# Expert rows gathered by slot from token order, instead of scattered by token into slot order

**Trace summary.** The page is one execution under the profiler, slowest core; times in us unless marked ns, Lnnn a source line. Parts: engine busy times, 40 slices in busy tenths (PEclk is TensorE's granted clock), DMA queues, the critical chain, the costliest instruction groups (busy, mean ns, idle before and its releaser), DMA issues.

```text
span 1760.8 us, 29143 instructions
## 1 busy us (share of the span) xinstructions
PE 1485.6 (84%) x8458; PEld 688.8 (39%) x8458; DVE 1251.1 (71%) x2830; ACT 940.1 (53%) x1851; POOL 437.7 (25%) x299
## 2 busy tenths in 40 slices
PE   6757575779999999999605847999999999889998
PEld 2222222433344434333405722334333344266665
DVE  8699999558888888883431156888888888144444
ACT  4743333144777777778402332677777777642121
POOL 6489899111101001101043070001100011100000
PEclk9888799976999999999657955899999999979999
DMA  2112223022211211210341242211211111000001
GB/s 78 39 60 74 81 68 114 24 77 51 56 43 41 54 41 41 55 28 15 101 146 57 59 90 78 56 43 42 55 41 41 51 37 36 1 19 18 18 18 33
DMA packets 67252, 91.56 MB, mean 52 GB/s; under 512 B 13912, under 2 KB 49952, under 8 KB 67040
## 3 DMA queue, kind: packets, MB, share of 16 engines
q1 hardware_dynamic: 65136, 86.52, 17.3%
q0 software_dynamic: 2048, 4.20, 1.2%
HBM read 74.36 MB, written 16.32 MB: 52 GB/s over the span
## 4 chain that ended last, share of the span: by engine, by line
PE 69%; DVE 18%; ACT 6%; POOL 4%; issue 2%; DMA 1%; DVEq 0%; SPq 0%; POOLq 0%; ACTq 0%
PE psum_a L1148 16%; PE psum_a L1129 15%; PE psum_b L1117 13%; DVE arena L589 6%; DVE arena L556 4%; PE psum_a L1874 4%; PE psum_b L1874 4%; PE psum_a L309 2%; PE psum_b L1883 2%; ACT psum_a L480 2%; PE psum_a L1883 2%; POOL expert_inputs L1633 2%; PE psum_a L1132 2%; DVE extra L1392 1%; ACT arena L1301 1%
## 5 line engine op out<-in xcount | busy, mean ns | idle before, releaser
L1301 ACT ACTIVATE arena<-psum_a 128x512 f32<-128x512 f32 (+3 forms) x1280 | 594.0, 538 | 136.5 <-PE psum_a L1129 72.0
L1392 DVE TENSOR_REDUCE extra<-psum_b 128x1 f32<-128x512 f32 x768 | 488.0, 684 | 59.4 <-PE psum_b L1117 51.0
L1129 PE MATMUL psum_a<-arena 75*128 75x512 bf16 (+3 forms) x1280 | 417.0, 353 | 3.2 <-ACT arena L1301 1.8
L1117 PE MATMUL psum_b<-arena 72*128 72x512 bf16 (+2 forms) x1234 | 399.9, 362 | 3.3 <-DVE extra L1392 2.3
L1148 PE MATMUL psum_a<-arena,extra 128*32 128x512 f32 (+5 forms) x2944 | 312.5, 508 | 1.8 <-ACT arena L1301 1.4
L1389 DVE CUSTOM_DVE_ANT_0 extra<-psum_b,mask_q 128x128 bf16<-128x128 f32 (+3 forms) x512 | 224.9, 487 | 41.7 <-PE psum_b L1117 28.1
L1129 PEld LDWEIGHTS psum_a<-arena 75*128 75x128 bf16 x1280 | 119.1, 98 | 280.5 <-ACT arena L1301 206.7
L294 POOL TENSOR_TENSOR arena<-arena,extra 128x1024 f32<-128x1024 f32 x48 | 170.8, 3573 | 40.9 <-DVE arena L589 28.8
L1000 POOL TENSOR_TENSOR arena<-arena 128x512 f32<-128x512 f32 x64 | 81.5, 1273 | 399.0 <-ACT arena L1292 268.1
L1117 PEld LDWEIGHTS psum_b<-arena 72*128 72x128 bf16 x1234 | 114.3, 99 | 104.8 <-DVE extra L1392 13.6
L1148 PEld LDWEIGHTS psum_a<-arena,extra 128*32 128x32 f32 x2944 | 82.2, 108 | 119.6 <-ACT arena L1301 51.2
(11 more groups left out here) (309 smaller groups left out, 1717.6 us busy)
## 6 DMA issues: line engine op xcount, KB each, us to landing
arena<-q_parts SPq DMA_DIRECT2D x186, 96.0 KB
arena<-k_parts SPq DMA_DIRECT2D x186, 96.0 KB
extra<-c_rows SPq DMA_DIRECT2D x32, 512.0 KB, 3.6
arena<-in_L_ffn_fc_w_dram SPq DMA_DIRECT2D x32, 256.0 KB, 6.2
k_parts<-arena SPq DMA_DIRECT2D x40, 128.0 KB, 2.4
q_parts<-arena SPq DMA_DIRECT2D x24, 128.0 KB, 2.4
arena<-in_L_ffn_w_dram SPq DMA_DIRECT2D x24, 128.0 KB, 2.1
expert_inputs<-zeros SPq DMA_DIRECT2D x4, 512.0 KB, 6.1
```

What stands on the lines that cost most here:

```text
L1117: m = e.matmul(ps[:, at:at + width], s.mq[0:ROWS, b, i * P:(i + 1) * P], s.mk[0:ROWS, b, c * CW:c * CW + width], start=True, stop=True)
L1129: m = e.matmul(score_bank(p)[:, at:at + width], s.ek[0:ROWS + 3, b, j * P:(j + 1) * P], s.eq[0:ROWS + 3, b, (c + 1) * CW - width:(c + 1) * ...
L1301: m = e.activation(probabilities(s, b, kind, quad, k, width), score_bank(p)[:, at:at + width], ACT.Exp)
L1392: m = e.tensor_reduce(s.mpart[:, i, c:c + 1], ps[:, at:at + length], AX.X, ALU.max)
```

**Old kernel.**

- time, median of 3: 1761.51 us (1761.41 to 1762.88)
- the profiled execution: 1762.54 us, span 1760.8 us
- TensorE busy, over the span: 84%
- GpSimd busy, over the span: 25%
- moved by the DMA engines, 862 to 897 us: 240 GB/s (expert weights)
- moved by the DMA engines, 897 to 941 us: 54 GB/s
- granted clock of TensorE, 862 to 897 / 897 to 941 / 960 to 1003 us: 0.51 / 0.50 / 1.00
- final gathers, 32, landing after issue: 3.1 us median

**Computes.**

```python
xt = layer_norm(hidden, ln2_w, ln2_b).reshape(T, D)        # T = 2048, D = 128
logits = xt @ router_w                                     # E = 16
probs = softmax(logits); m1, m2 = one-hot of the best and the second best expert
loc1 = jnp.cumsum(m1, axis=0) - 1.0
loc2 = jnp.cumsum(m2, axis=0) - 1.0 + m1.sum(axis=0, keepdims=True)
C = 2 * math.ceil(T / E)                                   # 256
m1 = m1 * (loc1 < C); m2 = m2 * (loc2 < C)
...                                                        # g1, g2: the two gates, normed
xin = jnp.einsum('tec,td->ecd', dispatch, xt)              # dispatch: one-hot of (expert, slot)
h = gelu(jnp.einsum('ecd,edf->ecf', xin, fc1_w) + fc1_b)   # F = 512
eout = (jnp.einsum('ecf,efd->ecd', h, fc2_w) + fc2_b) * 0.8
moe_out = jnp.einsum('tec,ecd->td', combine, eout)
```

**Patch.** The rows of `xt` are stored to DRAM in token order as soon as they are normed. VectorE writes, for each of the 32 (tile, pick) pairs, a one-hot row per token over the 256 slots (`place_rows`); TensorE multiplies it with the token's number (split in partition and tile, both exact in bfloat16) placed at its expert. The sum is the token number for each slot and expert. GpSimd then gathers each expert's rows, two transfers of 128 rows, into its buffer. The slot numbers for the final gathers are worked out after that. The fill with zeros falls away but for one tile, the weights come in after the store of `xt` and are waited for in two halves, and the sum `x2` moves ahead of the picks on GpSimd.

```diff
@@ -1558,14 +1558,27 @@
         place = cut(2048, 512).rearrange("p (t s e) -> p t s e", s=2, e=E0)
         before = cut(2560, 512).rearrange("p (t s e) -> p t s e", s=2, e=E0)
         largest, second, index, total, = (cut(3072 + 16 * i, 16) for i in range(4))
-        slot_of, kept, gates, dump_row, to_scatter, to_gather = (cut(3136 + 32 * i, 32).rearrange("p (t s) -> p t s", s=2) for i in range(6))
+        slot_of, kept, gates, place_of, to_gather = (cut(3136 + 32 * i, 32).rearrange("p (t s) -> p t s", s=2) for i in range(5))
         ids_int = cut(3328, 256).bitcast(I32)
-        dump_int = cut(3584, 32).bitcast(I32)
-        scatter_int, gather_int = (cut(3616 + 32 * i, 32).bitcast(I32) for i in range(2))
-        zeros = sb("zeros", [P, 1024])
-
-        DUMP = SLOTS
-        xin_dram = nc.dram_tensor("expert_inputs", [SLOTS + 2 * T, D], F32).ap()
+        token_of = cut(3584, ST * E0).rearrange("p (s e) -> p s e", e=E0)
+        token_int = cut(3616, ST * E0).bitcast(I32)
+        gather_int = cut(3648, 32).bitcast(I32)
+        zeros = sb("zeros", [P, D])
+
+        counted_int = slot(11)[:, 512:512 + CAP].bitcast(I32)
+        counted = slot(11)[:, 768:768 + CAP // 2].bitcast(BF16)
+        where_int = slot(11)[:, 1024:2048].bitcast(I32).rearrange("p (t j e) -> p t j e", j=2, e=E0)
+        where = extra[:, 0:512].bitcast(BF16).rearrange("p (t j e) -> p t j e", j=2, e=E0)
+        token_parts = extra[:, 512:1024].bitcast(BF16).rearrange("p (t j e) -> p t j e", j=2, e=E0)
+
+        def place_rows(n):
+
+            return slot((4, 7)[n // 16]).bitcast(BF16)[:, n % 16 * CAP:(n % 16 + 1) * CAP]
+
+        def token_bank(s):
+            return psum_ab[s][:, 2 * CW:2 * CW + 2 * E0].rearrange("p (j e) -> p j e", e=E0)
+
+        xt_dram = nc.dram_tensor("routed_rows", [T, D], F32).ap()
         eout_dram = nc.dram_tensor("expert_outputs", [SLOTS + P, D], F32).ap()
 
         zeros_set, dram_zeroed = sem("zeros_set"), sem("dram_zeroed")
@@ -1574,8 +1587,9 @@
         logits_filled, picks_ready, places_filled, routed = sem("logits_filled"), sem("picks_ready"), sem("places_filled"), sem("routed")
         moe_iota, fc1_b_read = sem("moe_iota"), sem("fc1_b_read")
         shifted_ready, exp_ready = sem("shifted_ready"), sem("exp_ready")
-        scattered, gathered = sem("scattered"), [sem(f"gathered{c}") for c in range(NC)]
-        fc_loaded = [sem(f"fc_loaded{b}") for b in range(4)]
+        xt_stored, place_rows_ready = sem("xt_stored"), sem("place_rows_ready")
+        gathered = [sem(f"gathered{c}") for c in range(NC)]
+        fc_loaded = [sem(f"fc_loaded{b}") for b in range(2)]
         x_exp_loaded = [sem(f"x_exp_loaded{b}") for b in range(2)]
         x_exp_turned, x_exp_read, h_filled, h_ready, y_filled, y_exp_ready = (
             sem(n) for n in ("x_exp_turned", "x_exp_read", "h_filled", "h_ready", "y_filled", "y_exp_ready"))
@@ -1586,12 +1600,8 @@
         def moe0_zero(e):
 
             e.wait_ge(zeros_set, 1)
-            rows_each = 1024 // D
-            for i in range(SLOTS // (P * rows_each)):
-                e.dma_start(xin_dram[i * P * rows_each:(i + 1) * P * rows_each, :].rearrange("(p r) d -> p (r d)", p=P),
-                            zeros[:, :]).then_inc(dram_zeroed, 16)
-            e.dma_start(eout_dram[SLOTS:SLOTS + P, :], zeros[:, 0:D]).then_inc(dram_zeroed, 16)
-        ZEROED = 16 * (SLOTS // (P * 8) + 1)
+            e.dma_start(eout_dram[SLOTS:SLOTS + P, :], zeros[:, :]).then_inc(dram_zeroed, 16)
+        ZEROED = 16
 
         def moe0_sync(e):
             e.wait_ge(att0.filled, tail_at(att0, "ctx", NC - 1))
@@ -1599,41 +1609,46 @@
             e.dma_start(fc1_b_raw, a["L0_ffn_fc1_b"].rearrange("e (k p) -> (e k) p", p=P)).then_inc(moe_loaded, 16)
             e.dma_start(router_w, a["L0_ffn_router_w"]).then_inc(moe_loaded, 16)
 
+            for c in range(NC):
+                e.wait_ge(chunk_normed, MAMBA_CHUNKS + NC + c + 1)
+                e.dma_start(xt_dram[c * CW:(c + 1) * CW, :].rearrange("(t p) d -> p t d", p=P), tiled(xt)[:, 4 * c:4 * c + 4, :]).then_inc(xt_stored, 16)
             e.wait_ge(hidden2_ready, NC)
             for x in range(E0):
-                e.dma_start(fc1(x), a["L0_ffn_fc1_w"][x, :, :]).then_inc(fc_loaded[x % 4], 16)
-                e.dma_start(fc2(x), a["L0_ffn_fc2_w"][x, :, :].rearrange("(k p) n -> p k n", p=P)).then_inc(fc_loaded[x % 4], 16)
-
-            def inputs(x, b):
-                e.dma_start(x_exp[:, b, :, :], xin_dram[x * CAP:(x + 1) * CAP, :].rearrange("(s p) d -> p s d", p=P)).then_inc(x_exp_loaded[b], 16)
+                e.dma_start(fc1(x), a["L0_ffn_fc1_w"][x, :, :]).then_inc(fc_loaded[2 * x // E0], 16)
+                e.dma_start(fc2(x), a["L0_ffn_fc2_w"][x, :, :].rearrange("(k p) n -> p k n", p=P)).then_inc(fc_loaded[2 * x // E0], 16)
 
             def store(x, b):
                 e.wait_ge(y_exp_ready, x + 1)
                 e.dma_start(eout_dram[x * CAP:(x + 1) * CAP, :].rearrange("(s p) d -> p s d", p=P), y_exp[:, b, :, :]).then_inc(y_exp_stored[b], 16)
 
-            e.wait_ge(scattered, 16 * 2 * NT)
-            for x in range(2):
-                inputs(x, x)
             for x in range(E0):
-                if x + 2 < E0:
-                    e.wait_ge(x_exp_turned, x + 1)
-                    inputs(x + 2, x % 2)
-                if x >= 1:
-                    store(x - 1, (x - 1) % 2)
-            store(E0 - 1, (E0 - 1) % 2)
+                store(x, x % 2)
 
         def moe0_pool(e):
             e.wait_ge(hidden2_ready, NC)
             e.iota(ids_int, pattern=[[0, NT], [1, E0]], base=0, channel_multiplier=0).then_inc(moe_iota, 1)
-            e.iota(dump_int, pattern=[[P, NT], [T, 2]], base=DUMP, channel_multiplier=1).then_inc(moe_iota, 1)
+            e.iota(counted_int, pattern=[[1, CAP]], base=1, channel_multiplier=0).then_inc(moe_iota, 1)
+            e.iota(where_int[:, :, 0, :], pattern=[[0, 2 * NT], [0, E0]], base=0, channel_multiplier=1).then_inc(moe_iota, 1)
+            e.iota(where_int[:, :, 1, :].rearrange("p (t s) e -> p t s e", s=2), pattern=[[1, NT], [0, 2], [0, E0]], base=0,
+                   channel_multiplier=0).then_inc(moe_iota, 1)
+            e.wait_ge(moe_iota, 4)
+            e.tensor_copy(where, where_int).then_inc(moe_iota, 1)
+            e.tensor_tensor(x2, x1, hidden2, ALU.add).then_inc(x12_ready, 1)
+            e.wait_ge(moe_iota, 5)
+            e.wait_ge(picks_ready, 1)
+            for j in range(2):
+                e.tensor_tensor(token_parts[:, :, j, :], where[:, :, j, :], picks_bf.rearrange("p (t e) -> p t e", e=E0), ALU.mult).then_inc(moe_iota, 1)
+            e.wait_ge(xt_stored, 16 * NC)
             e.wait_ge(routed, 1)
+            for x in range(E0):
+                if x >= 2:
+                    e.wait_ge(x_exp_turned, x - 1)
+                for s in range(ST):
+                    e.indirect_dma_start(out=x_exp[:, x % 2, s, :], out_offset=None, in_=xt_dram,
+                                         in_offset=bass.IndirectOffsetOnAxis(ap=token_int[:, s * E0 + x:s * E0 + x + 1], axis=0)).then_inc(x_exp_loaded[x % 2], 16)
+            e.wait_ge(x12_ready, 1)
             e.wait_ge(dram_zeroed, ZEROED)
-            for t in range(NT):
-                for k in range(2):
-                    e.indirect_dma_start(out=xin_dram, out_offset=bass.IndirectOffsetOnAxis(ap=scatter_int[:, 2 * t + k:2 * t + k + 1], axis=0),
-                                         in_=xt[:, t * D:(t + 1) * D], in_offset=None).then_inc(scattered, 16)
-            e.tensor_tensor(x2, x1, hidden2, ALU.add).then_inc(x12_ready, 1)
-            e.wait_ge(x12_ready, 1)
+            e.wait_ge(routed, 2)
             for b in range(2):
                 e.wait_ge(y_exp_stored[b], 16 * E0 // 2)
             for t in range(NT):
@@ -1656,11 +1671,17 @@
 
             e.matmul(psum_a[:, 0:CW], tri_bf[:, :], picks_bf, start=True, stop=True)
             e.matmul(psum_a[:, CW:2 * CW], ones_bf[:, :], picks_bf, start=True, stop=True).then_inc(places_filled, 1)
+            e.wait_ge(moe_iota, 7)
+            for n in range(2 * NT):
+                e.wait_ge(place_rows_ready, n + 1)
+                for s in range(ST):
+                    i = e.matmul(token_bank(s), place_rows(n)[:, s * P:(s + 1) * P], token_parts[:, n, :, :], start=(n == 0), stop=(n == 2 * NT - 1))
+            i.then_inc(places_filled, 1)
             e.wait_ge(routed, 1)
 
             def turn_inputs(x):
                 b = x % 2
-                e.wait_ge(x_exp_loaded[b], 16 * (x // 2 + 1))
+                e.wait_ge(x_exp_loaded[b], 16 * ST * (x // 2 + 1))
                 if x >= 2:
                     e.wait_ge(x_exp_read, x - 1)
                 for s in range(ST):
@@ -1669,7 +1690,7 @@
 
             def up(x):
                 b = x % 2
-                e.wait_ge(fc_loaded[x % 4], 32 * (x // 4 + 1))
+                e.wait_ge(fc_loaded[2 * x // E0], 32 * E0 // 2)
                 e.wait_ge(x_exp_read, x + 1)
```

(23 more changed lines are left out.)

**Estimate beforehand.** Bound by a serial chain before the experts, not engine throughput: tokens about 902.5, rows about 907, VectorE's chain to about 911.5, so the first product near 912 instead of 942.15, 30 us less; 1731 us, range 1725 to 1738.

**After the run.** New time over old: 0.9842, so faster.

The changed kernel takes 1736.54 us (median of 4 executions, 1732.06 to 1737.24) beside 1762.20 us before: a ratio of 0.9842, 95% interval 0.9825 to 0.9859. The profiled execution took 1732.06 us, with a span of 1730.3 us.

The account below looks back on a forecast made before the run.

Parts of the forecast that it names:

- the one-hot part: Before the gathers: 32 one-hot rows of 256 elements with two products each, 7 to 9 us together, tokens known about 902.5.
- the handover: Between the one-hot products and the known tokens: handover and small copies, about 2 us.
- old slot and gate chain: VectorE's slot and gate steps, due before it copies the turned rows: 8.9 us, to about 911.5.
- the landing of the rows: Two gathers, 1.3 us apart and landing in 2.2 to 3, bring the first expert's rows at about 907.
- The opposite case: One-hot rows at 0.69 us add 14 us, slow gathers 16 us: about 1762 us, slightly slower; slower given 0.02.
- The 6.9 us: Gather landing time in the opposite case, taken from the slowest scatter; holds up each pair of experts by 2.3 us.
- the hold: In the expert stage of the opposite case: gathers landing late delay each pair of experts by 2.3 us, 16 us in all.
- cheaper one-hot rows: Allowance in the range: one-hot rows costing less than forecast, part of a few us either way.
- a slower clock: Allowance in the range: a slower TensorE clock, part of a few us either way.

**Why the prediction was right, and where two of its steps were off.**

**The main cause.** The gain is that the serial issue of the scatters has left the path. Before, GpSimd issued 32 indirect transfers at 1.26 us each between the slot numbers and the first expert product, and all had to land before the reload. The kernel before with 30 of the 32 left out and all else kept, the zero fill, the reload and the weights too, took 1724.9 us instead of 1763.0, 38.1 us less; its first product came 36.7 us earlier. The changed kernel does not issue fewer transfers: it has 32 gathers of 0.94 us, but two of them are enough for an expert and the others hide under TensorE. The distance from the first transfer to the first product fell from 45.3 to 8.5 us.

**What the change pays back.** The transfers start 8.9 us later than before, counted from the end of the attention (37.6 against 28.7 us). So 36.8 - 8.9 = 27.9 us are left at the first product, and 28.4 us at the first of the gathers that collect the experts' outputs.

**The forecast at the first product: 30 us earlier; measured: 28.0 (942.15 to 914.13).** Two errors partly cancelled.

- The step that failed: the prediction gave the addition of `x2`, which the change moves ahead of the picks on GpSimd, no cost and no word. GpSimd is idle there, but VectorE is not: its affine step on two SBUF operands lasted 4.87 us instead of 0.69 beside the 5.01 us addition. Beside the iotas and the cast of GpSimd two tiny steps went from 0.17 to 0.68 and from 0.16 to 0.61 us, and in all the picks were 5.0 us late. With the addition put back behind the gathers the step took 0.69 us, and the first product came 4.2 us earlier (the whole kernel took 1727.3 us instead of 1736.7, which is more than that step explains; no trace shows where the rest lies). The Trainium skill, page "SBUF — State Buffer", section "Terms", says that VectorE and GpSimd arbitrate for one shared port pair, held exclusively for a whole instruction, so that the loser "fully blocks". The traces agree: the held step ended 0.55 us after the addition did, and a step of 16 elements, in the kernel before with 30 scatters left out, ended 0.04 us after it. The Trainium skill, page "GPSIMD Engine Reference", section "Specifications", names VectorE instructions with two SBUF inputs among those that contend. That also agrees: 0.42 us operations with a PSUM operand ran unhurt during the same addition when it was put beside the expert products.
- The sizes of the one-hot part were too large. The rows and their products were put at 7 to 9 us, from a 0.28 us cast for 256 elements, with 2 us for the handover. Measured: 32 rows in 6.4 us, 0.2 us each in bfloat16, with the products keeping pace, and 1.1 us from the last row to the token numbers, with 0.9 us more to the first gather. The tokens were forecast for 902.5; without the 5.0 us stall they would have been out at 899.8.

**Right: what comes last before the first product.** The forecast had VectorE's old slot and gate chain there, at 8.9 us, and not the landing of the rows. It measured 8.8 us (904.78 to 913.56). With VectorE's gate steps moved behind its first two copies the first product came 1.5 us earlier, not 3, because TensorE turns the second expert's rows before the first product and then waited for them. So the two are only 1.5 us apart. That the first rows wait for VectorE was foreseen; that four gathers and not two have to land was not.

**Right: the expert stage does not change.** From the first product to the first gather of the experts' outputs the kernel took 66.1 us before and 65.7 after. The gathers land in 3.1 us in the median, 4.9 at most, and TensorE waited for rows only at the start. The opposite case, in which the change gains nothing, needed one-hot rows of 0.69 us and landings of 6.9 us; neither came. The 6.9 us were also misread: they are put down to the slowest scatter, but they belong to the fill with zeros, and the 32 scatters by themselves landed in 2.2 to 2.4 us. By the prediction's own terms the hold would have been 2.5 + 6.9 - 7.5 = 1.9 us for each pair of experts, not 2.3. So that case was weaker than it was made out to be.

**Right: the total, with a spread that was not foreseen.** The forecast was 1731 us in 1725 to 1738; measured 1736.5, which is inside by 1.5 us only. The stage gained 28.4 us, the median 25.7. The range left a few us for cheaper one-hot rows and a slower clock. It named neither the stall nor a clock that rises at two points, so that both still fell inside it is in part luck. In the second attention, which the change does not touch, TensorE's granted clock rises from half (1.2 GHz) to full (2.4 GHz) at one of two points some 8 us apart. Two of the changed kernel's eight executions took 1731 to 1732 us, six 1736 to 1737, and in the one trace of each kind 4.0 of the 5.3 us between them lie there; the other 1.3 us lie later, at another stretch of lower clock. What picks the one or the other, and whether the later start of the stage has a part in it, was not tried.

**What to carry to other kernels.**

Where indirect transfers cost one engine over 1 us of issue each, it is not their number that counts but how many must be out before the next engine can begin: turn a scatter of everything into gathers by consumer, even if finding the inverse list takes some 9 us of VectorE, as it did here (895.88 to 904.78). Before an elementwise operation is moved into a hole of GpSimd, look at what VectorE does in that hole; here a long addition held up VectorE's steps on two SBUF operands and left alone the two that read PSUM. And a part that is put in front of another has to be priced against the engine's program order: the first expert's rows could be copied 3 us earlier, but TensorE turned the second expert's rows before it used them, and that could not start earlier.

**What the runs showed of the hardware that was not expected.**

A 16-element VectorE operation on two SBUF operands took 4.39 us (0.17 us otherwise) when a 4.52 us addition of GpSimd had started 0.17 us before it: the hold lasted to the end of the other's instruction, for 16 elements as for 512 (4.87 us instead of 0.69). It seems to work both ways: the same addition took 5.01 us when a VectorE step of 0.68 us on two SBUF operands was under way as it began, 4.5 us alone.

The clock of TensorE can rise 8 us earlier or later at the same place of the same program, with TensorE busy all the time in both. Here that was 4.0 of the 5.3 us between two executions of the changed kernel, and the 5.3 us are a fifth of the change's gain. A difference of this size between two kernels says little before the stage in question has been compared by itself.
